# Constants, two stacks and one projection moved into the pair-bias stretch of a fused attention and long-convolution kernel

## What was changed

SyncE's order is altered, and one projection of TensorE is moved. The channel bias (`cbias`, 96 KB) is loaded with the weights. Image 0 (`XR`, 256 KB) and the row constants (`brow`, 384 KB) are loaded behind chunk 12 and no longer behind the stacks. The transposed image 1 (`XT`, 256 KB) is loaded behind chunk 20 and no longer between stacks 1 and 2. Stack 0 is issued behind chunk 28 and stack 1 behind chunk 30; before, both came behind chunk 31. TensorE does the query projection of image 1 behind chunk 20 and no longer in step 1. GpSimd waits for `brow` once, ahead of its steps.

```diff
             for which in range(4):
                 sp.dma_start(W[:, which, :, :], w[which].rearrange("(k p) d -> p k d", p=P)).then_inc(const_loaded, 16)
                 next_pair(BUFFERS + which)
-            sp.dma_start(bcol_sb[:, :, :], bcol).then_inc(const_loaded, 16)
+            for dst, src in ((bcol_sb, bcol), (cbias_sb, cbias)):
+                sp.dma_start(dst[tuple(slice(None) for _ in src.shape)], src).then_inc(const_loaded, 16)
             load_xt(0)
             for chunk in range(BUFFERS + 4, CHUNKS):
                 next_pair(chunk)
-            stack(sp, 0, 0)
-            stack(sp, 0, 1)
-            sp.wait_ge(xts_ready, 2)
-            load_xt(1)
+                if chunk == 12:
+                    load_x(0)
+                    sp.dma_start(brow_sb[:, :, :], bass.AP(tensor=brow.tensor, offset=brow.offset,
+                                                           ap=[[0, P], [D, 3], [1, D]])).then_inc(brow_loaded, 16)
+                if chunk == 20:
+                    sp.wait_ge(xts_ready, 2)
+                    load_xt(1)
+                if chunk == CHUNKS - 4:
+                    stack(sp, 0, 0)
+                if chunk == CHUNKS - 2:
+                    stack(sp, 0, 1)
             stack(sp, 0, 2)
             stack(sp, 0, 3)
-            load_x(0)
-            sp.dma_start(brow_sb[:, :, :], bass.AP(tensor=brow.tensor, offset=brow.offset,
-                                                   ap=[[0, P], [D, 3], [1, D]])).then_inc(late_loaded, 16)
-            sp.dma_start(cbias_sb[:, :, :], cbias).then_inc(late_loaded, 16)
             sp.wait_ge(filt_stored, 16 * LAYERS)
...
             values(0)
-            pair_chunks(19, CHUNKS)
+            pair_chunks(19, 21)
+            next_q(1)
+            pair_chunks(21, CHUNKS)
             turn_bias(CHUNKS - 1)
...
-                if begins(n, 1):
+                if begins(n, 2):
                     next_q(n)
                 if begins(n, 1):
                     next_k(n)
...
             split_xt_high(0)
             split_xt_low(0)
+            pool.wait_ge(brow_loaded, 16)
...
                 pool.wait_ge(xr_loaded, 16 * n + 16)
-                if isinstance(n, int) and n == 0:
-                    pool.wait_ge(late_loaded, 16 * 2)
```

More of the change, by code:

```diff
@@ L123, in build @@
         const_loaded = sem("const_loaded")
-        late_loaded = sem("late_loaded")
+        brow_loaded = sem("brow_loaded")
         filt_loaded = sem("filt_loaded")
@@ L590, in _ @@
                 act.dma_start(filters_dram[layer], taps[:, layer, :]).then_inc(filt_stored, 16)
-            act.wait_ge(const_loaded, 16 * 5)
+            act.wait_ge(const_loaded, 16 * 6)
             nc.scalar.mul(bq_scaled[:, :], bcol_sb[:, 0, :], SCALE).then_inc(bq_ready, 1)
@@ L735, in _ @@
                                                 decay_sb[:, :], ALU.mult))
-            dve.wait_ge(const_loaded, 16 * 5)
+            dve.wait_ge(const_loaded, 16 * 6)
             nc.vector.tensor_scalar_mul(W[:, 0, :, :].rearrange("p k d -> p (k d)"),
@@ L914, in _ @@
             pool.wait_ge(const_made, 1)
-            pool.wait_ge(const_loaded, 16 * 5)
+            pool.wait_ge(const_loaded, 16 * 6)
             def split_xt_high(n):
```

## The program it belongs to

```python
# layer 0, for each image n
q, k, v = msa @ Wq + bq, msa @ Wk + bk, msa @ Wv + bv      # 8 heads of 32
scores = einsum('bnhid,bnjhd->bnhij', q, k) / sqrt(32)
pb = transpose(pair @ Wpb + bpb, (0, 3, 1, 2))             # pair: 256 x 256 x 128
attn = softmax(scores + pb[:, None])
x = layernorm(msa + (attn @ v) @ Wo + bo) * gamma + beta
# layers 1 to 3
hx, hy = implicit_filter(z, X...), implicit_filter(z, Y...)  # 3 sine layers, times decay
k = einsum('ijk,imk->ijmk', hx, hy)[0]                     # outer product: separable
y = irfft2(rfft2(x) * rfft2(k))[:256, :256]
x = y + x * bias[:, None, None]
```

## The kernel as it stood

| | before |
|---|---|
| times, three executions | 1416.8, 1425.96, 1426.68 us |
| median | 1425.96 us |
| profiled execution, time and span | 1416.8 us, 1415.0 us |
| busy: TensorE, VectorE, ScalarE, GpSimd | 96%, 85%, 83%, 80% |
| granted TensorE clock, mean | 0.986 |
| DMA moved, mean over the span | 192 GB/s |
| last chunk's product starts | 96.35 us |
| first scores of image 0 start | 98.99 us |

### Profiler output for the unedited kernel

The page is one execution under the profiler, slowest core; times in us unless marked ns, Lnnn a source line. Parts: engine busy times, 40 slices in busy tenths (PEclk is TensorE's granted clock), DMA queues, the critical chain, the costliest instruction groups (busy, mean ns, idle before and its releaser), DMA issues.

```text
span 1415.0 us, 47934 instructions
## 1 busy us (share of the span) xinstructions
PE 1360.7 (96%) x12464; PEld 1242.1 (88%) x12464; DVE 1205.4 (85%) x4322; ACT 1170.3 (83%) x3719; POOL 1130.5 (80%) x1925
## 2 busy tenths in 40 slices
PE   5868999999999999999999999999999999999996
PEld 2337999999999999999999999999999999999985
DVE  4316999999999999999999999999999999999983
ACT  2447888888888888888888888888888888888882
POOL 0016888898889888898889888988889888988883
PEclk8989999999999999999999999999999999999998
DMA  9997788888888889889888988988988888888863
GB/s 352 418 348 161 170 182 182 187 180 185 180 195 173 188 183 188 179 187 182 185 186 178 185 181 189 175 189 182 188 178 185 182 186 180 185 177 187 180 139 53
DMA packets 185910, 271.94 MB, mean 192 GB/s; under 512 B 23840, under 2 KB 124064, under 8 KB 181792
## 3 DMA queue, kind: packets, MB, share of 16 engines
q1 hardware_dynamic: 185456, 271.08, 85.9%
q10 hardware_dynamic: 432, 0.59, 0.1%
HBM read 119.99 MB, written 17.37 MB: 97 GB/s over the span
## 4 chain that ended last, share of the span: by engine, by line
PE 87%; DMA 5%; SPq 2%; POOL 2%; DVE 2%; issue 2%; ACT 1%; POOLq 0%; DVEq 0%; ACTq 0%
PE C_bank L211 19%; PE T_bank L439 15%; PE C_bank L216 11%; PE S_bank L415 9%; PE A_bank L454 8%; PE A_bank L427 6%; PE A_bank L466 6%; PE C_bank L232 6%; PE A_bank L232 6%; DMA pair_sb<-in_pairT 3%; SPq L243 2%; POOL PR L960 1%; PE T_bank L370 1%; DMA TP<-filters_dram 1%; DMA STACK<-QKS 1%
## 5 line engine op out<-in xcount | busy, mean ns | idle before, releaser
L960 POOL TENSOR_SCALAR PR<-PR,inv_sum 128x256 f32<-128x256 f32 x1024 | 511.7, 516 | 53.4 <-DVE inv_sum L811 49.8
L622 ACT ACTIVATE PR<-PR,neg_max 128x256 f32<-128x256 f32 x1024 | 511.1, 505 | 16.9 <-DVE neg_max L802 11.6
L802 DVE CUSTOM_DVE_ANT_0 PR<-S_bank,PB 128x256 f32<-128x256 f32 x1024 | 380.7, 417 | 79.8 <-PE S_bank L415 74.4
L439 PE MATMUL T_bank<-ident_sb,PR 128*128 128x128 f32 x2048 | 268.9, 273 | 4.9 <-POOL PR L960 2.1
L211 PE MATMUL C_bank<-TXS,XS 128*128 128x256 f32 x1152 | 262.8, 317 | 8.6 <-ACT XS L660 6.1
L211 PE MATMUL C_bank<-TYS,US 128*128 128x256 f32 x1152 | 255.9, 312 | 3.2 <-ACT U L667 2.9
L439 PEld LDWEIGHTS T_bank<-ident_sb,PR 128*128 128x128 f32 x2048 | 228.2, 140 | 9.5 <-POOL PR L960 6.1
L636 ACT COPY PT<-T_bank 128x512 f32<-128x512 f32 x384 | 213.2, 590 | 23.1 <-PE T_bank L439 23.0
L415 PE MATMUL S_bank<-STACK 128*128 128x256 f32 x1024 | 194.1, 302 | 3.9 <-DMA STACK<-QKS 2.3
L622 ACT ACTIVATION_READ_ACCUMULATOR PR<-PR,neg_max 128x1 f32 x1024 | 197.6, 193 | 0.0
L211 PEld LDWEIGHTS C_bank<-TXS,XS 128*128 128x128 f32 x1152 | 176.7, 191 | 11.2 <-issue 10.1
(11 more groups left out here) (69 smaller groups left out, 2762.0 us busy)
## 6 DMA issues: line engine op xcount, KB each, us to landing
STACK<-QKS SPq DMA_DIRECT2D x1024, 128.0 KB, 2.4
TP<-filters_dram SPq DMA_DIRECT2D x192, 256.0 KB, 5.0
pair_sb<-in_pairT SPq DMA_DIRECT2D x32, 1024.0 KB, 8.8
XT<-in_xT SPq DMA_DIRECT2D x64, 256.0 KB, 5.5
XR<-in_x SPq DMA_DIRECT2D x64, 256.0 KB, 4.7
out<-OUT SPq DMA_DIRECT2D x64, 256.0 KB, 4.9
W<-in_w SPq DMA_DIRECT2D x4, 256.0 KB, 9.8
filters_dram<-taps ACTq DMA_DIRECT2D x3, 192.0 KB, 9.8
```

What stands on the lines that cost most here:

```text
L439: last = nc.tensor.transpose(T_bank[h % 2][:, j * L + b * P:j * L + (b + 1) * P], PR[:, h, b, j * P:(j + 1) * P], ident_sb[:, :])
L622: nc.scalar.activation(PR[:, h, b, :], PR[:, h, b, :], ACT.Exp, bias=neg_max[:, h, b:b + 1], scale=-1.0, accum_out=row_sum[:, h, b:b + 1]) ...
L802: nc.vector.tensor_tensor_reduce(out=PR[:, h, b, :], in0=S_bank[h % 2][:, b * L:(b + 1) * L], in1=PB[:, h, b, :], scale=-1.0, scalar=3.0e3 ...
L960: nc.gpsimd.tensor_scalar(PR[:, h, b, :], PR[:, h, b, :], inv_sum[:, h, b:b + 1], 1.0, ALU.mult, ALU.mult).then_inc(norm_done, 1)
```

## Timing with the edit

Change in run time: +0.75%.

The changed kernel takes 1435.52 us (median of 9 executions, 1430.18 to 1438.68), against 1425.96 us for the kernel before, timed beside it (9 executions, 1416.8 to 1430.61). The ratio is 1.0075, with a 95% interval from 1.0053 to 1.0097, so the change costs about 10.7 us by this ratio (the medians alone are 9.6 us apart). The profiled execution has a span of 1433.1 us.

A forecast was written before the change was run, and what follows sets the result against it. The start was taken as bound by DMA at 425 GB/s until all 32 chunks land. Added 3.6 us less 4.2 us removed gave a net -0.6 us; the forecast was 1424 us, range 1415 to 1430 us.

The forecast's parts named there:

- The place of the effect: Only the start, before the first scores, changes; the loop over the 64 images, 20.5 us each, keeps its code.
- The strongest way to a slower result: In the loop, another order of transfers and GpSimd work costs each image 0.25 us, 16 us in all, giving 1442 us.
- The price of the early loads: At the start, image 1's transposed load, image 0, row constants and channel bias ahead of the last chunks add 2.4 us.
- The price of the stacks: At the start, stack 1 ahead of the last chunk adds 1.2 us (512 KB); stack 0 already shares its time.
- The gain from the wait for stack 2 and from the query projection: At the start, a 1.63 us wait and image 1's 2.56 us projection leave the path, 4.2 us off.

## Looking back

### Why the prediction was wrong

Forecast were 1424 us, with a range from 1415 to 1430 us; measured were 1435.52 us. The main cause of the 11 us is the place of the two stacks. A stack is a copy within the on-chip memory, four transfers of 128 KB, from one group of 32 partitions to each of the four groups. The changed kernel puts two of them into the stream of 1024 KB loads, the chunks of the pair tensor, that bounds the start of the kernel. This stream has a free beat of 2.48 us, so that four chunks take 9.92 us; the last four took 11.46 us before and 21.07 us after. With stacks 0 and 1 put back behind the last chunk, and all else as changed, the kernel took 1421.99 us against 1420.83 us for the kernel before (ratio 1.0006, 0.9988 to 1.0024). With the two stacks moved alone, in the kernel before, the last four chunks took 21.5 us and not 11.5 us, and the kernel was slower by a ratio of 1.0052 (1.0024 to 1.008).

Point by point:

- **The place of the effect.** The prediction said that only the start changes and that the loop is bound as before. This held for nearly all of it: the shift is 12.12 us when the last chunk is multiplied, 12.29 us at the first scores of image 1 and 12.28 us at those of image 42. The strongest way to a slower result that the prediction named, 0.25 us more for each image, did not occur. The profiled spans differ by 5.8 us more, which arise at the very end and are not explained; the medians differ by 9.6 us.
- **The price of the early loads.** 992 KB ahead of the last chunks were put at 2.4 us, by 425 GB/s. Up to chunk 27 the shift was 2.51 us. That it agrees so well is in part luck, as the start of the stream varies by up to 2 us between profiles. Counted from chunk 12 to chunk 27, where 896 of the 992 KB are loaded, the kernel before took 38.22 us, and the five kernels with the early loads took 2.6 to 3.7 us more (2.70 us in the changed kernel). So the term was somewhat too small.
- **The price of the stacks: the step that failed.** The prediction put stack 1 at 1.2 us, since 512 KB at 425 GB/s take that long, and took stack 0 as paid for already. The last four chunks took 9.61 us longer than before. With the stacks and filter loads that stand behind the last chunk held back until it was multiplied, the four chunks took 18.52 us: the two stacks ahead cost 8.6 us over the free beat, 4.3 us each, and what stands behind the last chunk adds 2.6 us. The rate of the chunk stream was applied to a transfer of another shape. With the DMA share full, the chunks alone move 424 GB/s and the mixture 224 GB/s from 88 to 92 us. With the same bytes copied between all 128 partitions (which no longer arranges them as the scores need) the DMA engines moved 391 to 421 GB/s from 88 to 100 us, and the four chunks took 13.1 us. With 32 partitions, but no crossing between groups, they took 20.8 us. The kernel before had already shown it: behind its last chunk, with a full DMA share, it moved 233 GB/s from 100 to 104 us, and 774 of these 930 KB were in packets of stacks.
- **The gain from the wait for stack 2 and from the query projection.** The prediction took 4.2 us off the path. Both left it, but from the first scores to those of head 6 the time fell only from 10.03 to 8.73 us, by 1.3 us. New waits stand in their place: 0.50 and 0.28 us for VectorE's maxima, and 1.26 us before the key projection for ScalarE's copy of `V`. The key projection also runs slower: the granted clock was 0.50, the lower level of 1.2 GHz, from 118 to 120.7 us, and it took 2.72 us until the next scores, where it had 0.92 and 1.54 us before. By image 1's first scores, 0.7 us of the gain were left. Against a price of 3.6 us, as forecast, that would have been a loss of 2.9 us and not a gain of 0.6 us.
- **What the prediction left out: the clock behind the last chunk.** From the last chunk's product to the first scores the changed kernel takes 3.50 us, where it was 2.64 us, 0.9 us more. TensorE, busy for only 1.05 of the 4 us from 88 to 92 us, had a granted clock of 0.50 from 96 to 112 us, and the last chunk's product takes 1.93 us and not 1.06 us.

Added up, 2.5 us of early loads, 9.6 us in the last four chunks and 0.9 us behind them, less 0.7 us of gain, give the shift of 12.3 us.

The Trainium skill bears on the failed step. Its page "SBUF — State Buffer", section "Door 1: The DMA port swizzle (why `[64,N]` ≈ `[32,N]`)", says that a transfer to partitions 0..31 reaches 8 of the 16 ports of that memory and tends to 218 GB/s, where one over all 128 partitions tends to 436 GB/s. The traces agree with both levels, 221 to 260 GB/s in the stretches with many stack packets and 424 GB/s without. By its figure a stack alone would take an estimated 2.4 us (524,288 bytes at 218 GB/s); measured in the stream it cost 4.3 us, and the measurement decides.

The difference between 2.4 and 4.3 us is, for the most part, that the chunk loads themselves get slower beside a stack. The packet records of the traces show it (median and 90th percentile of the time that one packet took, ns; chunk packets are 8192 bytes):

```
                                   chunk packets, 8192 B      stack packets
                                   70-84 us     84-112 us     84-112 us
changed kernel                     312, 319     331, 581      148, 181  (2048 B)
stacks 0, 1 ahead, the rest held   312, 319     320, 562      159, 228  (2048 B)
stacks 0, 1 back behind chunk 31   312, 319     312, 319      139, 165  (2048 B)
stacks over 128 partitions         312, 319     312, 320       46, 55   (1024 B, filter loads among them)
```

With two stacks among the chunks, more than a tenth of the chunk packets take over 560 ns in place of 312 ns; with the stacks behind the chunks, or spread, a tenth is over 320 ns at most. In the kernel that holds the rest back, the packets of the two stacks fill all 16 DMA engines for an estimated 5.2 us (their times added up and divided by 16), and what the chunk packets take beyond 312 ns fills them for 3.8 us more. The sum, 9.0 us, is near the 8.6 us that the two stacks cost: of the 4.3 us of a stack a little over half is its own packets, and the rest is the slowing of the chunks beside it. "DMA: Bandwidth & Descriptors", another page of the Trainium skill, says in "Back-pressure in remote DMA" that a saturated destination port holds up the engines that share the path to it. It says so of copies between cores; that the same happens here fits the packet times, but no run isolates the port itself.

### What to carry to other kernels

Price a transfer by the rate of its own shape and not by that of the stream around it: a copy between 32 partitions moved at about half the rate, and between larger loads it cost 4.3 us for 512 KB that looked like 1.2 us. A full DMA share with half the GB/s was the sign of it, and it could be read in the kernel before. Put such copies behind the last load that the critical path waits for; a copy whose layout allows it can be spread over all 128 partitions, which this one's does not. And before a step is taken off the path, look at what would stand next in line, since here 4.2 us of removed work were worth 1.3 us at first and 0.7 us one image later.

### What was not expected of the hardware

A narrow copy slows the wide loads beside it: 8192-byte packets went from 312 ns to over 560 ns in the slowest tenth. And the DMA engines did not finish a load together: with two stacks ahead of it and nothing behind it, the last chunk was waited for until 107.21 us, while the mean share of the engines from 104 to 108 us was only 0.13.
